# Audio tower: row routing and the sends moved to other slots, projections spread over six slots

## The chip, the cores and the metric

One Trainium2 chip, one core of it. The metric is the device time of one launch in microseconds (us). A run is one execution; a kernel's time is the median of its runs. One more execution is recorded by the profiler, and all rows below come from it.

## The reference, cut to what matters

32 rows of audio become 250 tokens of width 192 each. Two parts of the reference are touched.

The integer attention of layer 0 projects the normalised tokens, rounds the result to 8 bits twice (once with one scale for all of q, k and v, then with a scale for each), and rounds the scores to 8 bits as well. The scale of that last rounding needs the largest and the least score of the whole tensor, so the kernel goes through all rows once for these alone:

```python
qkv = jnp.einsum('bnc,oc->bno', x, fq_weight(w_qkv)) + b_qkv
qkv, _ = fq_act(qkv)
q, _ = fq_act(qkv[:, :, :C]); k, _ = fq_act(qkv[:, :, C:2 * C]); v, _ = fq_act(qkv[:, :, 2 * C:])
attn = jnp.einsum('bhnd,bhmd->bhnm', q, k) * attn_scale
attn, kv_scale = fq_act(attn)                 # 12 heads, 250 x 250 scores each
```

The mixture of experts of layer 0 takes the two best of 8 experts for each token, behind an ordinary softmax attention and a layer norm:

```python
h2 = _ln(x, ln2_g, ln2_b).reshape(B * S, D)
logits = h2 @ gate_w + gate_b
wts, sel = jax.lax.top_k(logits, TOPK)        # the kernel gives each choice a slot of its expert
```

## The kernel before, in words

The kernel runs pass after pass; within a pass each engine has its own instruction stream, written out by hand, and the engines wait for one another by semaphores. `rows_deep(eng, step, depth)` calls a step function once for each row that enters the pipeline, with the rows at several depths of it; from the `depth // 2 * 2`-th step on it is a hardware loop of two steps per turn. Steps before that and at the end have some of the rows missing (None).

**quantise_pass** (lines 704 to 903) has three rows in flight: `a` is projected by TensorE, `r` is quantised by ScalarE and VectorE, and `b1` has its scores computed and reduced. A step has six slots, one for each pair of heads. In a slot TensorE computes the scores of a pair (`scores`, L796: eight matmuls in bf16, two PSUM buffers, so pair p waits until pair p-2 is reduced) and VectorE reduces them twice (`pair`: L870 the row maxima, L871 the least). Between the scores TensorE does the projections of row `a`: in slots 1, 2 and 3 two of the six head groups each (`project_heads`, L346 and L347, four f32 matmul instructions for each group), in slot 4 the values of both halves of the row (`project_values`, L352 and L353); slots 0 and 5 have scores alone. ScalarE then reads all six groups from PSUM in one instruction (L829, `x1`) and the values in another (L830, `v1`); before it may do so it rescales row `r` (L823 to L825). VectorE rounds row `r` a first time at the start of a step (`first_quantiser`, L851, L853) and a second time behind pair 2 (`second_quantiser`, L859 to L862, which releases the scores of the row's next step through `qk_ready`), and ends a step with four small instructions (`row_end`, L876 to L881). TensorE's next projection waits until `x1` was read (`x1_done`), its values until `v1` was (`v1_done`).

**softmax_attention_pass** (lines 1443 to 2056) has eight rows in flight (`l, a, n0, b1 ... b5`) and again six slots. In a slot TensorE does scores of two rows (`scores`: L1641 forward, which VectorE reduces in L1942, `row_top`; L1649 turned, which ScalarE reads). The forward scores have one PSUM buffer, so those of slot s wait for the `row_top` of slot s-1 (`top_done`). The rest of a step goes between these. What the change touches:

- In slot 0 TensorE projects row `b4` out (L1736, L1738) and, just ahead of it, counts the experts chosen by row `b5` (`ranks`, L1727, L1728, into columns 448 to 479 of `ps_c`; the counts up to each token in `ps_low`, of the whole tile in `ps_sum`). VectorE in slot 0: `residual(b4)` (L1987 to L1992, with the statistics of layer norm 3) and then `assign(b5)` (L2023 to L2030), six small instructions that turn the counts into slot numbers. Only then comes the `row_top` of slot 1.
- In slot 1 VectorE normalises row `b4` into `zn` (L209), once the transfers that read this buffer two rows before have landed (`sent`). TensorE turns `zn` in slot 2 (L330), over the whole of `ps_c`.
- In slots 1 to 4 VectorE takes row `a` through layer norms 1 and 2 (`stage_a`); slot 2 has `norm_apply` (L209, `ax`), slot 4 makes `z` (L1969), which needs the inverse root of norm 2.
- GpSimd does in every step: the inverse roots of norm 3 (row `b4`) and norm 1 (row `a`), two indirect transfers of row `b5` (`send(b5, 0)`, L1913), the inverse root of norm 2, two more transfers (`send(b5, 1)`). An inverse root is L190; a transfer waits for `slots_ready`.
- SyncE stores slots and weights of row `b5` at the end of its step (L1607, L1608), behind the store of `hx`.

Of the kernel before, what the change touches and what calls it, by code (L numbers as in the profile page):

```python
# [21 lines left out]
ALU = mybir.AluOpType  # L22
# [681 lines left out]
def quantise_pass(nc, io, keep):  # L704


    with ExitStack() as stack:
# [22 lines left out]
        stored = [c.sem(f"stored{u}") for u in range(2)]  # L730
        max_stored = [c.sem(f"max_stored{u}") for u in range(2)]
        qkv_ps = c.sem("qkv_ps")
        x1_done = c.sem("x1_done")
# [39 lines left out]
        @block.tensor  # L773
        def _(pe):
            pe.wait_ge(inited, 1)

            def project(r, n):

                if n < 3:
                    if n == 0:  # L780
                        pe.wait_ge(xnT_in[r.u], r.k * 16 + 16)
                        pe.wait_ge(x1_done, r.b + 1)
                    for m in (2 * n, 2 * n + 1):
                        project_heads(nc, ps_qk, keep["wqkv"], xnT[:, r.u], m, m)
                else:
                    pe.wait_ge(v1_done, r.b + 1)
                    project_values(nc, ps_v, keep["wqkv"], xnT[:, r.u]).then_inc(qkv_ps, 1)

            def scores(r, p):
                if p == 0:  # L790
                    pe.wait_ge(qk_ready, r.b + 1)
                pe.wait_ge(pair_done, r.b * PAIRS + (p + 1))
                for e in range(2):
                    g, at = (2 * p + e) // 4, HPB * ((2 * p + e) % 4)
                    for t in range(2):
                        last = nc.tensor.matmul(ps_s[0:TR, p % 2, e, t, 0:S], qk[at:at + HPB, r.u, g, t * TR:t * TR + TR],  # L796
                                                qk[at:at + HPB, r.u, GROUPS + g, :], start=True, stop=True)
                last.then_inc(scores_ps, 1)

            def step(a, r, b1):  # L800
                for p in range(PAIRS):
                    if b1 is not None:
                        scores(b1, p)
                    if a is not None and 1 <= p < 5:
                        project(a, p - 1)

            rows_deep(pe, step, 3)

        @block.scalar
        def _(act):  # L810
            act.sem_inc(x1_done, 1)
            act.sem_inc(v1_done, 1)
# [7 lines left out]
            def step(a, r, b1):  # L820
                if r is not None:
# [4 lines left out]
                                         bias=magic[0:TR, :]).then_inc(x2_ready, 1)  # L826
                if a is not None:
                    act.wait_ge(qkv_ps, a.b + 1)
                    nc.scalar.activation(x1[:], ps_qk[:, :, 0:S], ACT.Identity, scale=inv1, bias=magic[:]).then_inc(x1_done, 1)  # L829
                    nc.scalar.activation(v1[0:TR], ps_v[0:TR, :, 0:D], ACT.Identity, scale=par(keep, "inv1", TR),  # L830
# [11 lines left out]
        def _(dve):  # L842
# [5 lines left out]
            def first_quantiser(r):  # L848

                dve.wait_ge(x1_done, r.b + 2)  # L850
                nc.vector.tensor_scalar(i1[:], x1[:], par(keep, "top1"), MAGIC, ALU.min, ALU.subtract)  # L851
# [34 lines left out]
            def step(a, r, b1):  # L886
                if r is not None:
                    first_quantiser(r)
                if b1 is not None:
                    ch.start(b1.b * per_row + ahead)  # L890
                for p in range(PAIRS):
                    if b1 is not None:
                        pair(b1, p)
                    if r is not None and p == 2:
                        second_quantiser(r)
# [547 lines left out]
def softmax_attention_pass(nc, io, keep, expert_weights):  # L1443
# [15 lines left out]
    with ExitStack() as stack:  # L1459
# [96 lines left out]
        routing = c.sem("routing")  # L1556
        placing = c.sem("placing")
        chain_a = c.sem("chain_a")
        chain_c = c.sem("chain_c")
# [337 lines left out]
        def _(pool):  # L1897
# [33 lines left out]
        def _(dve):  # L1931
# [65 lines left out]
            def choose(r, n):  # L1997
# [17 lines left out]
                else:  # L2015
                    nc.vector.tensor_tensor(mask[0:TR], hot[0:TR, 0], hot[0:TR, 1], ALU.add).then_inc(mask_ready, 1)
                    assert chr_.n == per_row

            def assign(r):
# [4 lines left out]
                ch.link(nc.vector.tensor_tensor(rank[0:TR], filled[0:TR], ps_low[0:TR], ALU.add))  # L2024
                ch.of(nc.vector.tensor_tensor(filled[0:TR, 0], filled[0:TR, 1], ps_sum[0:TR, 1], ALU.add))
                ch.of(nc.vector.tensor_tensor(work[0:TR], hot[0:TR], rank[0:TR].unsqueeze(1).to_broadcast([TR, 2, 2, EXPERTS]),
# [5 lines left out]
            def step(l, a, n0, b1, b2, b3, b4, b5):  # L2032
                for s in range(PAIRS):
# [1308 lines left out]
```

## Time and profile before

| what | us |
|---|---|
| median of 3 runs | 4861.14 (4858.63 to 4865.66) |
| the profiled execution | 4864.32 |
| its span (first to last instruction) | 4862.3 |
| TensorE busy (matmul) | 3444.7 (71%) |
| VectorE busy | 2746.0 (56%) |
| ScalarE busy | 1878.4 (39%) |
| GpSimd busy | 677.0 (14%) |
| granted TensorE clock, mean over the span | 0.736 of full |

The quantising pass lies between 439.5 us and 1075 us of the span: there TensorE is busy for 530.13 us, VectorE for 533.38 us and ScalarE for 149.66 us. The softmax attention pass has its first `row_top` at 1990.2 us and its last transfer of a row at 2825.0 us.

How to read it: times are us from the start of the span. A row of a timeline has start, duration, engine, line, operation, what it writes and reads, and, in brackets, how long its engine sat idle before it and what released it. PE is TensorE, DVE VectorE, ACT ScalarE, POOL GpSimd, SPq the queue of SyncE. A matmul's end is modelled, so the distance between two starts says more than a duration. A busy engine is not an engine at its peak: the granted clock is 0.50 in some passes and 1.00 in others.

### The profile page before, as it was taken

The numbers are of one execution on the slowest core, as the hardware profiler recorded it, in microseconds if no ns is written. First come the engines' busy times: TensorE is split into PE (matmuls) and PEld (weight loads), VectorE is DVE, ScalarE is ACT, GpSimd is POOL, SyncE is SP. The second block draws the span as 40 slices with busy tenths as digits, with TensorE's granted clock in tenths as the row PEclk, the third lists the DMA queues.
The fourth block names the chain that finished last, engine by engine and source line by source line (L and its number), as shares of the span: only waits on it lengthen the run. The fifth ranks groups of instructions, "written<-read, shape, count | busy, mean of one in ns | idle before, by whom it ended". The sixth has DMA issues, their size and how long they took to land. (4 is left out here: it accounts for less than half of the span.)

```text
span 4862.3 us, 78117 instructions
## 1 busy us (share of the span) xinstructions
PE 3444.7 (71%) x22417; PEld 2449.5 (50%) x22418; DVE 2746.0 (56%) x6196; ACT 1878.4 (39%) x3711; POOL 677.0 (14%) x666
## 2 busy tenths in 40 slices
PE   3997888857888862588888859999737750029940
PEld 2665555533333322355555548888726640029940
DVE  3666888888999986477777632222146527002222
ACT  1111222218888862255555425555312210015520
POOL 1000000000000000023233210000047400230024
PEclk9998555555555555699999979999967655559975
DMA  2111111110011002322222221111244331321134
GB/s 82 47 44 36 38 34 35 34 35 27 28 33 33 28 28 84 136 68 71 73 72 72 63 48 47 48 47 48 38 118 123 109 89 75 50 65 49 51 90 134
DMA packets 334105, 295.38 MB, mean 61 GB/s; under 512 B 152769, under 2 KB 303984, under 8 KB 333381
## 3 DMA queue, kind: packets, MB, share of 16 engines
q1 hardware_dynamic: 292277, 244.05, 17.3%
q0 software_dynamic: 36864, 37.31, 3.2%
q10 hardware_dynamic: 4880, 13.03, 0.7%
q8 instruction: 38, 0.62, 0.1%
q14 instruction: 46, 0.38, 0.0%
HBM read 159.51 MB, written 133.97 MB: 60 GB/s over the span
## 5 line engine op out<-in xcount | busy, mean ns | idle before, releaser
L2340 PE MATMUL experts_ps_o<-weights_w,experts_gT 128*128 x2424 | 447.6, 335 | 0.0
L2380 ACT ACTIVATE experts_gT<-experts_ps_h,experts_w1s 128x128 f32<-128x128 f32 x1212 | 335.3, 375 | 288.8 <-PE experts_ps_h L2331 288.8
L2340 PEld LDWEIGHTS experts_ps_o<-weights_w,experts_gT 128*128 128x128 f32 x2424 | 388.3, 190 | 24.4
L2446 DVE TENSOR_TENSOR experts_out<-experts_ps_o,weights_b 128x192 f32<-128x192 f32 x202 | 72.3, 358 | 570.5 <-PE experts_ps_o L2340 570.5
L2441 DVE COPY experts_w1s<-weights_w 128x1158 f32 x202 | 154.6, 765 | 377.4 <-ACT experts_gT L2380 192.4
L2373 ACT ACTIVATE experts_xT<-experts_ps_x,weights_gb 128x128 f32<-128x128 f32 x404 | 163.3, 455 | 515.0 <-PE experts_ps_x L2317 515.0
L1942 DVE TENSOR_REDUCE fattn_top<-fattn_ps_s 125x4 f32<-125x1000 f32 x192 | 230.5, 1201 | 161.0 <-PE fattn_ps_s L1641 158.3
L2327 PE MATMUL experts_ps_h<-experts_xT,experts_w1s 128*128 128x128 f32 x2424 | 308.5, 277 | 0.0
L1818 ACT ACTIVATE fattn_pT<-fattn_ps_t 125x1000 f32<-125x1000 f32 x192 | 192.9, 1004 | 252.7 <-PE fattn_ps_t L1649 252.6
L2327 PEld LDWEIGHTS experts_ps_h<-experts_xT,experts_w1s 128*128 128x128 f32 x2424 | 289.0, 193 | 0.6
L870 DVE TENSOR_REDUCE quant_row_max<-quant_ps_s 125x4 f32<-125x1000 f32 x192 | 229.6, 1196 | 70.8 <-PE quant_ps_s L796 70.8
L2316 PE MATMUL experts_ps_x<-kept_ident,experts_x 128*128 128x128 f32 x202 | 59.4, 294 | 288.3 <-DMA experts_x<-slotted 285.6
L1641 PE MATMUL fattn_ps_s<-fattn_kT,fattn_qT 32*125 32x250 f32 x1536 | 218.7, 402 | 60.3 <-DVE fattn_top L1942 34.4
L1231 DVE SCALAR_TENSOR_TENSOR isoft_e<-isoft_sq,kept_par,isoft_pw 125x1000 f32<-125x1000 f32 x192 | 241.0, 1255 | 12.4 <-DVE isoft_acc L1255 10.3
L1119 ACT ACTIVATE isoft_kn<-isoft_k,kept_par 125x1000 int16<-125x1000 int16 x192 | 216.9, 1130 | 74.7 <-DVE isoft_k L1214 74.7
L1064 PE MATMUL isoft_ps_oT<-isoft_e,isoft_vf 125*32 125x250 f32 x1536 | 181.9, 624 | 84.8 <-DVE isoft_e L1231 82.7
L871 DVE TENSOR_REDUCE quant_least<-quant_ps_s 125x1 f32<-125x1000 f32 x192 | 228.9, 1192 | 0.0
L346 PE MATMUL quant_ps_qk<-quant_xnT,kept_wqkv 96*128 96x250 f32 x384 | 209.8, 649 | 18.1 <-DMA quant_xnT<-xnT 15.0
L1124 ACT ACTIVATE isoft_sq<-isoft_rem,kept_par 125x1000 f32<-125x1000 int16 x192 | 215.8, 1124 | 3.3 <-DVE isoft_rem L1225 3.3
L1649 PE MATMUL fattn_ps_t<-fattn_qT,fattn_kT 32*125 32x250 f32 x1536 | 216.2, 399 | 0.8 <-ACT fattn_pT L1818 0.7
L1045 PE MATMUL isoft_ps_s<-isoft_maxT,isoft_chooser 36*125 (+1 forms) x384 | 209.3, 646 | 5.5 <-issue 2.7
L1113 ACT ACTIVATE isoft_t<-isoft_ps_s,kept_par 125x1000 int16<-125x1000 f32 x192 | 209.6, 1092 | 2.3 <-PE isoft_ps_s L1051 1.8
(427 smaller groups left out, 7365.3 us busy)
## 6 DMA issues: line engine op xcount, KB each, us to landing
experts_x<-slotted SPq DMA_DIRECT2D x202, 96.0 KB, 1.9
slot_out<-experts_out SPq DMA_DIRECT2D x202, 96.0 KB, 1.6
qk<-quant_qk SPq DMA_DIRECT2D x32, 375.0 KB
isoft_qk<-qk SPq DMA_DIRECT2D x32, 375.0 KB
hxl<-fattn_ax SPq DMA_DIRECT2D x32, 375.0 KB
fattn_cx<-hxl SPq DMA_DIRECT2D x32, 375.0 KB
weights_w<-in_w SPq DMA_DIRECT2D x16, 579.0 KB, 12.5
weights_w<-in_w SPq DMA_DIRECT2D x16, 576.0 KB, 13.4
```

Of the source, the lines that this page charges most:

```text
L346: nc.tensor.matmul(ps[:, slot, 0:S], w[0:DH, 0, m * 128:m * 128 + 128], xT[0:DH, 0, :], start=True, stop=False)
L870: ch.of(nc.vector.tensor_reduce(row_max[0:TR, r.u, 4 * p:4 * p + 4], s_, AX.X, ALU.max))
L871: nc.vector.tensor_reduce(least[0:TR, p:p + 1], s_, AX.XYZ, ALU.min).then_inc(pair_done, 1)
L1119: nc.scalar.activation(kn[0:TR, p % 2], k[0:TR, p % 2], ACT.Copy, scale=par(keep, "n_step", TR)).then_inc(kn_done, 1)
L1124: nc.scalar.activation(sq[0:TR, p % 2], rem[0:TR, p % 2], ACT.Square, bias=par(keep, "b_half", TR)).then_inc(sq_ready, 1)
L1231: nc.vector.scalar_tensor_tensor(e_[0:TR, slot(r, p)], sq[0:TR, p % 2], par(keep, "c_rest", TR), pw[0:TR, slot(r, p)].bitcast(BF16), ALU.a ...
L1641: last = nc.tensor.matmul(ps_s[0:TR, e, i, 0:S], qT[at:at + HPB, r.u, g, i * TR:i * TR + TR], kT[at:at + HPB, r.u, g, :], start=True, stop ...
L1649: last = nc.tensor.matmul(ps_t[0:TR, e, i, 0:S], kT[at:at + HPB, r.u, g, i * TR:i * TR + TR], qT[at:at + HPB, r.u, g, :], start=True, stop ...
L1942: nc.vector.tensor_reduce(top[0:TR, r.u, :, 2 * (p % 2):2 * (p % 2) + 2, p // 2].rearrange("p t h -> p h t"), ps_s[0:TR, :, :, 0:S], AX.X, ...
L2327: nc.tensor.matmul(ps_h[:, r.u, i % 2, at:at + SLOTS], w1s[:, r.u, i * 128:i * 128 + 128], xT[:, r.u, 0, :], start=(i < 2), stop=False, sk ...
L2340: last = nc.tensor.matmul(ps_o[:, r.u, 0:D], gT[:, r.u, i, :], w2[:, bass.ds(e, 1), i, :].squeeze(1), start=(i == 0), stop=(i == HC - 1))
L2380: last = nc.scalar.activation(gT[:, r.u, i, :], ps_h[:, r.u, i % 2, at:at + SLOTS], ACT.Gelu, bias=w1s[:, r.u, W1_BIAS + i:W1_BIAS + i + 1])
```

## The change

In the quantising pass TensorE now projects one head group in every slot, slots 0 to 5, instead of two in slots 1 to 3; the first half of the values follows the group of slot 3 and the second half that of slot 5. ScalarE reads groups 0 to 3 as soon as these are done (new semaphore `q_ps`) and groups 4 and 5 with the values behind slot 5; `x1_done` thus counts two for each row. VectorE's first quantiser moves from the start of the step to behind pair 1, its second from behind pair 2 to behind pair 4.

In the softmax attention pass VectorE copies the 32 counts to SBUF in slot 0 (new tile `counts`, new semaphore `counts_ready`), and the six instructions of `assign` run in slot 2, behind `stage_a`, from that copy. GpSimd issues all four transfers of row `b5` behind the inverse root of norm 2.

```diff
 def project(r, n):
-    if n < 3:
-        if n == 0:
-            pe.wait_ge(xnT_in[r.u], r.k * 16 + 16)
-            pe.wait_ge(x1_done, r.b + 1)
-        for m in (2 * n, 2 * n + 1):
-            project_heads(nc, ps_qk, keep["wqkv"], xnT[:, r.u], m, m)
-    else:
+    if n == 0:
+        pe.wait_ge(xnT_in[r.u], r.k * 16 + 16)
+        pe.wait_ge(x1_done, r.b * 2 + 1)
+    if n == 4:
+        pe.wait_ge(x1_done, r.b * 2 + 2)
+    last = project_heads(nc, ps_qk, keep["wqkv"], xnT[:, r.u], n, n)
+    if n == 3:
+        last.then_inc(q_ps, 1)
         pe.wait_ge(v1_done, r.b + 1)
-        project_values(nc, ps_v, keep["wqkv"], xnT[:, r.u]).then_inc(qkv_ps, 1)
+    if n in (3, 5):
+        t, w = n // 5, keep["wqkv"]
+        nc.tensor.matmul(ps_v[0:TR, t, 0:D], xnT[0:DH, r.u, 0, t * TR:t * TR + TR], w[0:DH, 0, QK:QKV], start=True, stop=False)
+        last = nc.tensor.matmul(ps_v[0:TR, t, 0:D], xnT[:, r.u, 1, t * TR:t * TR + TR], w[0:DH + 1, 1, QK:QKV], start=False, stop=True)
+    if n == 5:
+        last.then_inc(qkv_ps, 1)
...
-                    if a is not None and 1 <= p < 5:
-                        project(a, p - 1)
+                    if a is not None:
+                        project(a, p)
...
-                    act.wait_ge(qkv_ps, a.b + 1)
-                    nc.scalar.activation(x1[:], ps_qk[:, :, 0:S], ACT.Identity, scale=inv1, bias=magic[:]).then_inc(x1_done, 1)
+                    act.wait_ge(q_ps, a.b + 1)
+                    nc.scalar.activation(x1[:, 0:4], ps_qk[:, 0:4, 0:S], ...).then_inc(x1_done, 1)
+                    act.wait_ge(qkv_ps, a.b + 1)
+                    nc.scalar.activation(x1[:, 4:6], ps_qk[:, 4:6, 0:S], ...).then_inc(x1_done, 1)
...
-                if r is not None:
-                    first_quantiser(r)
                 for p in range(PAIRS):
                     if b1 is not None:
                         pair(b1, p)
-                    if r is not None and p == 2:
+                    if r is not None and p == 1:
+                        first_quantiser(r)
+                    if r is not None and p == 4:
                         second_quantiser(r)
...
+        counts = c.sb("counts", [128, 2, 2, EXPERTS])
...
-                if b5 is not None:
-                    send(b5, 0)
                 if a is not None:
                     inverse_root(nc, pool, ln2, a.b)
                 if b5 is not None:
+                    send(b5, 0)
                     send(b5, 1)
...
+            def take_ranks(r):
+                dve.wait_ge(ranks_ps, r.b + 1)
+                nc.vector.tensor_copy(counts[0:TR].rearrange("p k t e -> p (k t e)"), ps_c[0:TR, 448:480]).then_inc(counts_ready, 1)
+
             def assign(r):
-                dve.wait_ge(ranks_ps, r.b + 1)
+                dve.wait_ge(counts_ready, r.b + 1)
                 ...
-                ch.link(nc.vector.tensor_tensor(filled[0:TR, 1], filled[0:TR, 0], ps_sum[0:TR, 0], ALU.add))
+                ch.link(nc.vector.tensor_tensor(filled[0:TR, 1], filled[0:TR, 0], counts[0:TR, 1, 0], ALU.add))
                 ...
                     if s == 0 and b5 is not None:
+                        take_ranks(b5)
+                    if s == 2 and b5 is not None:
                         assign(b5)
```

## Rows read from the trace of the kernel before

**Rows 1.** Busy time by window: stretch, length, busy us (instructions) of each engine, PEclk granted, DMA.

```profile
500.00:1040.00 540.00, 471.71 (x1561) 318.28 (x1559) 462.21 (x581) 129.91 (x139) 0.00 (x0) 0.50 0.11 35
2130.00:2710.00 580.00, 513.05 (x5122) 331.43 (x5124) 430.75 (x1339) 306.80 (x574) 173.29 (x168) 1.00 0.26 72
```

**Rows 2.** Timeline of the quantising pass, TensorE: start, duration, instruction, idle before it.

```profile
711.39 0.68 PE L796 MATMUL quant_ps_s<-quant_qk 32*125 32x250 bf16 x4 [2.40 <-DVE quant_least L871]
...
719.93 0.68 PE L796 MATMUL quant_ps_s<-quant_qk 32*125 32x250 bf16 x4
...
721.53 1.04 PE L347 MATMUL quant_ps_qk<-quant_xnT,kept_wqkv 97*128 97x250 f32 x2
...
723.20 1.04 PE L347 MATMUL quant_ps_qk<-quant_xnT,kept_wqkv 97*128 97x250 f32 x2
...
724.17 0.68 PE L796 MATMUL quant_ps_s<-quant_qk 32*125 32x250 bf16 x4
...
724.78 1.00 PE L352 MATMUL quant_ps_v<-kept_wqkv,quant_xnT 96*125 96x192 f32 x2
...
727.63 0.69 PE L796 MATMUL quant_ps_s<-quant_qk 32*125 32x250 bf16 x8
...
750.26 0.68 PE L796 MATMUL quant_ps_s<-quant_qk 32*125 32x250 bf16 x4 [2.40 <-DVE quant_least L871]
```

**Rows 3.** Timeline of the same steps, VectorE and ScalarE.

```profile
711.37 0.18 DVE L876 TENSOR_REDUCE quant_ext<-quant_row_max 125x1 f32<-125x24 f32 x1
...
713.34 1.19 DVE L870 TENSOR_REDUCE quant_row_max<-quant_ps_s 125x4 f32<-125x1000 f32 x1
...
719.98 0.61 DVE L859 TENSOR_SCALAR quant_qk<-quant_x,kept_par 128x750 bf16<-128x750 f32 x1
...
721.34 1.20 DVE L870 TENSOR_REDUCE quant_row_max<-quant_ps_s 125x4 f32<-125x1000 f32 x1
...
727.74 1.60 ACT L829 ACTIVATE quant_x<-quant_ps_qk,kept_magic,kept_par 128x1500 f32<-128x1500 f32 x1 [11.77 <-PE quant_ps_v L353]
```

**Rows 4.** Busy time by window, start of the quantising pass (columns as in rows 1).

```profile
439.50:445.50 6.00, 5.96 (x14) 4.86 (x15) 0.00 (x0) 0.00 (x0) 0.00 (x0) 0.50 0.01 3
446.00:449.00 3.00, 3.00 (x18) 2.79 (x16) 0.00 (x0) 0.00 (x0) 0.00 (x0) 1.00 0.00 0
```

**Rows 5.** Timeline of one step of the softmax attention pass, VectorE and TensorE.

```profile
2226.92 0.15 DVE L2023 TENSOR_TENSOR kept_filled<-kept_filled,fattn_ps_c 125x8 f32<-125x8 f32 x1
...
2227.94 1.20 DVE L1942 TENSOR_REDUCE fattn_top<-fattn_ps_s 125x4 f32<-125x1000 f32 x1
...
2229.06 0.66 DVE L209 TENSOR_SCALAR fattn_zn<-fattn_x,fattn_n_mv,fattn_n_rstd 125x192 f32<-125x192 f32 x2
...
2229.28 0.48 PE L1641 MATMUL fattn_ps_s<-fattn_kT,fattn_qT 32*125 32x250 f32 x2 [1.30 <-DVE fattn_top L1942]
...
2231.92 0.66 DVE L209 TENSOR_SCALAR fattn_ax<-fattn_ax,fattn_n_mv,fattn_n_rstd 125x192 f32<-125x192 f32 x2
...
2233.83 1.20 DVE L1942 TENSOR_REDUCE fattn_top<-fattn_ps_s 125x4 f32<-125x1000 f32 x1 [1.24 <-PE fattn_ps_s L1641]
...
2236.06 0.17 DVE L2054 COPY fattn_logits<-fattn_ps_c 125x16 f32<-125x16 f32 x1
```

**Rows 6.** Waits between 2200 and 2600 us: who waited for whom, total us, times, longest.

```profile
PE fattn_ps_s L1641 <- DVE fattn_top L1942: 21.0, 17, 1.3
```

**Rows 7.** Timeline of the same step: GpSimd, SyncE's queue, the next step's zn.

```profile
2231.91 1.25 POOL L1913 DMA_INDIRECT slotted<-fattn_zn,fattn_slots  x1 [0.29 <-issue]
...
2236.24 0.72 POOL L190 TENSOR_TENSOR fattn_n_rstd<-fattn_n_ve,fattn_n_half 125x2 f32<-125x2 f32 x1 [1.59 <-DVE fattn_n_ve L202]
...
2237.53 0.27 SPq L1607 DMA_DIRECT2D slots<-fattn_slots  x1
...
2253.14 0.66 DVE L209 TENSOR_SCALAR fattn_zn<-fattn_x,fattn_n_mv,fattn_n_rstd 125x192 f32<-125x192 f32 x2
```

**Rows 8.** The transfers of L1913: time from issue to landing.

```profile
DMA to landing us min/median/max: 3.4/5.5/8.2
```

More of the change, by code:

```diff
@@ L731, in quantise_pass @@
         max_stored = [c.sem(f"max_stored{u}") for u in range(2)]
+        q_ps = c.sem("q_ps")
         qkv_ps = c.sem("qkv_ps")
@@ L777, in project @@
             def project(r, n):
-                if n < 3:
-                    if n == 0:
-                        pe.wait_ge(xnT_in[r.u], r.k * 16 + 16)
-                        pe.wait_ge(x1_done, r.b + 1)
-                    for m in (2 * n, 2 * n + 1):
-                        project_heads(nc, ps_qk, keep["wqkv"], xnT[:, r.u], m, m)
-                else:
-                    pe.wait_ge(v1_done, r.b + 1)
-                    project_values(nc, ps_v, keep["wqkv"], xnT[:, r.u]).then_inc(qkv_ps, 1)
+                if n == 0:
[6 more added lines that the diff above has]
+                    last.then_inc(q_ps, 1)
+                    pe.wait_ge(v1_done, r.b + 1)
+                if n in (3, 5):
+                    t, w = n // 5, keep["wqkv"]
+                    nc.tensor.matmul(ps_v[0:TR, t, 0:D], xnT[0:DH, r.u, 0, t * TR:t * TR + TR], w[0:DH, 0, QK:QKV],
+                                     start=True, stop=False)
+                    last = nc.tensor.matmul(ps_v[0:TR, t, 0:D], xnT[:, r.u, 1, t * TR:t * TR + TR], w[0:DH + 1, 1, QK:QKV],
+                                            start=False, stop=True)
+                if n == 5:
+                    last.then_inc(qkv_ps, 1)
             def scores(r, p):
@@ L810, in _ @@
         def _(act):
-            act.sem_inc(x1_done, 1)
+            act.sem_inc(x1_done, 2)
             act.sem_inc(v1_done, 1)
@@ L827, in step @@
                 if a is not None:
+                    act.wait_ge(q_ps, a.b + 1)
+                    nc.scalar.activation(x1[:, 0:4], ps_qk[:, 0:4, 0:S], ACT.Identity, scale=inv1, bias=magic[:])\
+                        .then_inc(x1_done, 1)
                     act.wait_ge(qkv_ps, a.b + 1)
-                    nc.scalar.activation(x1[:], ps_qk[:, :, 0:S], ACT.Identity, scale=inv1, bias=magic[:]).then_inc(x1_done, 1)
+                    nc.scalar.activation(x1[:, 4:6], ps_qk[:, 4:6, 0:S], ACT.Identity, scale=inv1, bias=magic[:])\
+                        .then_inc(x1_done, 1)
                     nc.scalar.activation(v1[0:TR], ps_v[0:TR, :, 0:D], ACT.Identity, scale=par(keep, "inv1", TR),
@@ L848, in first_quantiser @@
             def first_quantiser(r):
-                dve.wait_ge(x1_done, r.b + 2)
+                dve.wait_ge(x1_done, r.b * 2 + 4)
                 nc.vector.tensor_scalar(i1[:], x1[:], par(keep, "top1"), MAGIC, ALU.min, ALU.subtract)
@@ L1557, in softmax_attention_pass @@
         placing = c.sem("placing")
+        counts_ready = c.sem("counts_ready")
         chain_a = c.sem("chain_a")
@@ L2017, in choose @@
                     assert chr_.n == per_row
+            def take_ranks(r):
+                dve.wait_ge(ranks_ps, r.b + 1)
+                nc.vector.tensor_copy(counts[0:TR].rearrange("p k t e -> p (k t e)"), ps_c[0:TR, 448:480])\
+                    .then_inc(counts_ready, 1)
             def assign(r):
-                dve.wait_ge(ranks_ps, r.b + 1)
+                dve.wait_ge(counts_ready, r.b + 1)
                 ch = Chain(dve, placing)
                 ch.start(r.b * 5)
-                ch.link(nc.vector.tensor_tensor(filled[0:TR, 1], filled[0:TR, 0], ps_sum[0:TR, 0], ALU.add))
-                ch.link(nc.vector.tensor_tensor(rank[0:TR], filled[0:TR], ps_low[0:TR], ALU.add))
-                ch.of(nc.vector.tensor_tensor(filled[0:TR, 0], filled[0:TR, 1], ps_sum[0:TR, 1], ALU.add))
+                ch.link(nc.vector.tensor_tensor(filled[0:TR, 1], filled[0:TR, 0], counts[0:TR, 1, 0], ALU.add))
+                ch.link(nc.vector.tensor_tensor(rank[0:TR], filled[0:TR], counts[0:TR, 0], ALU.add))
+                ch.of(nc.vector.tensor_tensor(filled[0:TR, 0], filled[0:TR, 1], counts[0:TR, 1, 1], ALU.add))
                 ch.of(nc.vector.tensor_tensor(work[0:TR], hot[0:TR], rank[0:TR].unsqueeze(1).to_broadcast([TR, 2, 2, EXPERTS]),
```

## The prediction, made before the changed kernel was run

> **What bounds the kernel now.** I read the busy time by window first, then the timelines of one step of each of the two passes, then the waits.
>
> In the quantising pass TensorE runs at a granted clock of 0.50, its lower level of 1.2 GHz, and is busy 471.7 of 540 us (87%); VectorE is busy 462.2 of them (86%) [rows 1]. Neither is full, so the two hand the step to each other. The reader is to see that in the distance between two equal scores: two steps take 750.26 - 711.39 = 38.87 us, so one takes 19.44, and TensorE sits idle for 2.40 us ahead of each of these two scores until VectorE's last reduction is done [rows 2]. VectorE by itself needs less: three pairs take 719.98 - 713.34 = 6.64 us, six 13.28; the row's end and the first quantiser together 713.34 - 711.37 = 1.97; the second quantiser 721.34 - 719.98 = 1.36. That is 16.6 us [rows 3]. The other 2.8 us it waits for scores, because in slots 1 to 3 TensorE puts two head groups between two scores and takes 724.17 - 719.93 = 4.24 us for it [rows 2], where VectorE needs 2.21 for a pair. ScalarE is idle for 11.77 us at a time [rows 3].
>
> In the softmax attention pass TensorE is at the full clock of 1.00 (2.4 GHz) and busy 513.1 of 580 us (88%), VectorE 430.8 (74%) [rows 1]. TensorE sets the step, and its longest wait stands in one place: the scores of slot 2 come 1.30 us late, released by VectorE's `row_top` of slot 1 [rows 5], 17 times in 400 us and 21.0 us in all [rows 6]. That `row_top` starts at 2227.94, right behind the six instructions of `assign`, which began at 2226.92 [rows 5].
>
> **The change in the quantising pass.** Nothing is removed; the same matmuls are spread. A slot with one group costs the slot with two less one group. One group lies between the two rows of L347, 723.20 - 721.53 = 1.67, so 4.24 - 1.67 = 2.57 us. Values cost 727.63 - 724.78 = 2.85 us, a half 1.43 [rows 2]. Slots 0, 1, 2 and 4 take 4 x 2.57 = 10.28, slots 3 and 5 take 2 x (2.57 + 1.43) = 8.00: TensorE's step is 18.28 us of unbroken work. It could be 18.0, if the values join the projection without a gap: the last matmul ahead of scores takes 724.17 - 723.20 = 0.97 where one in the stream takes 1.67 / 2 = 0.83, and there are two such joins. It could be 18.5, if the new waits (`x1_done` in slot 4, `v1_done` now in slot 3) each cost a restart of the 0.1 to 0.2 us seen there. I take 18.3, since the loop's own turn comes on top.
>
> Does TensorE then wait for anyone? Laid out from the step's start, the scores stand at 0, 2.6, 5.1, 7.7, 11.7 and 14.3. VectorE reduces a pair in 2.21 and has the first quantiser (under 1.97) behind pair 1 and the second (1.36) behind pair 4; it ends pairs 0 to 4 at about 3.0, 5.5, 9.0, 11.2 and 14.6 and pair 5 at 18.2, and needs only 16.6 of the 18.3. Each score waits for the pair two before it and finds it done over 2 us earlier. The second quantiser is done at 16.0, ahead of the next step's scores at 18.3; if it came later than that, TensorE would wait. ScalarE's read of all groups takes 1.60 [rows 3]; now two thirds of it follow slot 3's group and the rest slot 5, and its first user (the first quantiser) comes two pairs, 4.4 us, later. Behind ScalarE's added wait on `q_ps` stand only these reads and the next step's rescaling, which waits for the first quantiser anyway; the 11.77 us of idle time hide it. SyncE's load of the next tokens waits for `qkv_ps`, now at the step's end; it is for the step after the next.
>
> So a step goes from 19.44 to 18.3, 1.14 us less, with 0.94 and 1.44 as ends. Of the 34 steps, 30 have projections and scores together: 30 x 1.14 = 34 us (28 to 43). In the first steps a row no longer waits for the whole read of the one before, at most 1.60 once; I take 1. Sum: 35 us.
>
> The granted clock is the soft spot. At the start of the pass TensorE did projections alone for 6.0 us at 0.50 and then had 1.00 for the next 3 [rows 4]; in the 540 us with scores between the projections it stayed at 0.50 [rows 1], though from slot 1 to the values' end (711.39 to 727.63) it hardly pauses [rows 2]. The changed step has no longer run of projections: 3.4 us at most between two scores, against 3.6 now (a slot less the 0.61 of its scores, 724.78 - 724.17). I leave the clock at 0.50. The Trainium skill (TensorE: Matmul & The Clock Gate, Part 1) says that the throttled state is the default and that activity releases it; by that rule the filled engine would rise to 1.00, which is rival 1. The trace of this pass, 87% busy at 0.50, does not bear it out.
>
> **The change in the softmax attention pass.** In slot 0 VectorE loses `assign`, 2227.94 - 2226.92 = 1.02 us, and gains the copy of 32 counts. No row has this copy; the one of 16 logits from the same PSUM bank takes 0.17 [rows 5], the small sum from it 0.15. I take 0.17 (0.10 to 0.20, as operations overlap by some hundredths). `row_top` of slot 1 starts 0.85 us earlier, and so do the scores of slot 2: 0.45 of the 1.30 stays. TensorE itself was free at 2229.28 - 1.30 = 2227.98, so nothing else holds it.
>
> `assign` now stands in slot 2 between `norm_apply` of row a (2231.92, 0.66 us) and the `row_top` of slot 3, ahead of which VectorE idles 1.24 us for TensorE's scores [rows 5]. 1.02 fits with 0.22 to spare. Without that cover every step would lose up to 1.02, and `row_top` of slot 3 and the logits behind it (2236.06) would be late next. The added wait on `counts_ready` is for VectorE's own copy of microseconds before.
>
> GpSimd's queue: the first two transfers (1.25 us each, about 0.3 between) move behind the inverse root of norm 2, which ends at 2236.24 + 0.72 = 2236.96 and waited for VectorE, not for the transfers (idle 1.59) [rows 7]. So the root gains nothing, and the four transfers fill 2237.2 to 2243.1; GpSimd's next work is the root of norm 3, a step later. SyncE stores the slots at 2237.53 [rows 7]; they now exist at about 2233.6, so it does not wait. 27 steps have rows n0, b4 and b5 together: 27 x 0.85 = 23 us (0 to 24).
>
> The transfers now run beside `z` and the choice of experts. In the trace the `norm_apply` at 2231.92 lies wholly inside a transfer (2231.91 to 2233.16 [rows 7]) and takes 0.66, as at 2229.06 without one [rows 5]; I cost it at nothing. The Trainium skill (SBUF — State Buffer, "SBUF: two separate sides") says that a two-port VectorE operation and a GpSimd operation exclude each other for a whole instruction. These rows do not show it; what it would do here is rival 2.
>
> **Sum.** 35 + 23 = 58 us. The profiled execution took 4864.3 (span 4862.3), 3.2 above the median of 4861.1. From 4864.3 the sum gives 4806; against the median 4803, which is the forecast. Its own range is 4794 to 4816.
>
> **Rivals** (times against the median).
>
> 1. *The clock rises in the quantising pass.* Then VectorE bounds the step with 16.7: 30 x (19.44 - 16.7) = 82 us, in all 106, 4755. For it: TensorE gets busier. Against it: [rows 1, 4] as above.
> 2. *VectorE's `z` is held up by a transfer.* One transfer, 1.25 us, in each of 27 steps: 34 us back, 4837. Against it: the two equal 0.66 [rows 5].
> 3. *The softmax gain is swallowed.* `assign` takes more than its 0.22 of spare cover, or the scores of slot 2 find another wait. 35 us stay, 4826. For it: the cover is thin.
> 4. *TensorE's step is nearer 18.9 than 18.3*, by joins and waits that no row has. 17 + 23 = 40, 4821.
> 5. *The change doesn't do what it says*: TensorE was the limit all along, and idle moves elsewhere. 4861. Against it: 2.40 us of idle in each step [rows 2].
> 6. *Slower: the buffer `zn` is still being read.* VectorE overwrites it one step later and waits for the transfers. The fourth now starts at 2237.2 + 3 x 1.55 = 2241.9 and lands 5.5 later, 2247.4, at worst 8.2, 2250.1 [rows 8]; the next `zn` is at 2253.14 - 0.85 = 2252.3 [rows 7]. The margin is 4.9. It decides from landings of 10.4 us on; to end 0.2% (10 us) slower, each of 27 steps must lose (58 + 10) / 27 = 2.5, landings of 12.9, and the time is then 4871. Against it: such a landing is not in the trace.
>
> **How the numbers follow.** Chances: forecast 0.69, rivals 1 to 6: 0.07, 0.03, 0.07, 0.05, 0.04, 0.05. The range of 4783 to 4830 holds the forecast with its ends and rivals 3 and 4; rivals 1, 2, 5 and 6 (0.19) lie outside. A difference of 0.2%, 10 us, is about what a measurement of this kernel can tell from none. Faster: 0.69 + 0.07 + 0.03 + 0.07 + 0.05 = 0.91; same 0.04; slower 0.05.
>
> **What would show it.** In the quantising pass: equal scores 18.0 to 18.5 us apart, no `DVE quant_least` ahead of them, VectorE waiting about 1.7 us a step, PEclk 0.50. In the other: the wait ahead of the scores of slot 2 down from 1.30 to about 0.45, the `row_top` of slot 3 still released by TensorE, steps 0.85 shorter, no VectorE wait at `zn`. The prediction is wrong if the quantising step stays above 18.8, if PEclk there is 1.00, or if `assign` pushes the `row_top` of slot 3.

## The result: 4790.6 us, a little more gained than forecast

The changed kernel takes 4790.55 us (median of 4 runs, 4786.76 to 4795.31), the kernel before 4863.4 beside it: a ratio of 0.9851, with a 95% interval of 0.9834 to 0.9868. The forecast was 4803 with a range of 4783 to 4830; the narrower range of its own sum, 4794 to 4816, does not hold the result. The profiled execution took 4788.98 us, 75.3 below the 4864.3 of before, where the sum had been 58.

Busy time by window of the changed kernel, in the middle of the two passes (columns as in [rows 1], and the rows that answer to it):

```profile
500.00:1000.00 500.00, 493.99 (x1544) 312.75 (x1544) 461.52 (x586) 138.52 (x166) 0.00 (x0) 0.50 0.12 38
2080.00:2640.00 560.00, 514.98 (x5139) 333.16 (x5137) 434.73 (x1369) 310.57 (x577) 172.10 (x168) 1.00 0.26 75
```

TensorE went from 87% to 99% busy in the quantising pass, at the same clock of 0.50, and from 88% to 92% in the softmax attention pass at 1.00. The quantising pass, from its first to its last computing instruction, shrank from 636.7 to 587.4 us, 49.3 less; the softmax attention pass from 854.8 to 829.3, 25.5 less. All the rest of the span went from 3370.7 to 3370.4.

**The quantising step.** Timeline of TensorE in one step of the changed kernel (answers to [rows 2]): the scores L805 of pair 0 with the group behind them, the group of slot 5 with half of the values, and the scores of pair 0 a step later.

```profile
703.72 0.68 PE L805 MATMUL quant_ps_s<-quant_qk 32*125 32x250 bf16 x4
704.33 1.20 PE L346 MATMUL quant_ps_qk<-quant_xnT,kept_wqkv 96*128 96x250 f32 x2
...
719.47 1.04 PE L347 MATMUL quant_ps_qk<-quant_xnT,kept_wqkv 97*128 97x250 f32 x2
720.30 0.85 PE L791 MATMUL quant_ps_v<-kept_wqkv,quant_xnT 96*125 96x192 f32 x2
720.94 0.85 PE L793 MATMUL quant_ps_v<-kept_wqkv,quant_xnT 97*125 97x192 f32 x2
721.72 0.68 PE L805 MATMUL quant_ps_s<-quant_qk 32*125 32x250 bf16 x4
```

721.72 - 703.72 = 18.00 us, with no idle time on any row between; the values start 0.83 behind the last projection, as one projection behind the other does. VectorE is now the one that waits, twice a step, 0.53 and 0.86 us (timeline of VectorE, answers to [rows 3]):

```profile
704.98 1.20 DVE L883 TENSOR_REDUCE quant_row_max<-quant_ps_s 125x4 f32<-125x1000 f32 x1 [0.53 <-DVE quant_acc L894]
...
716.02 1.20 DVE L883 TENSOR_REDUCE quant_row_max<-quant_ps_s 125x4 f32<-125x1000 f32 x1 [0.86 <-PE quant_ps_s L805]
```

The row's end marks whole rows. Where `quant_ext` is written, in the kernel before and then in the changed one (number of instructions, shortest/median/longest ns, first and last start):

```profile
L876 DVE TENSOR_REDUCE quant_ext<-quant_row_max x32: 178/178/179, 478.1 to 1072.4; 125x1 f32<-125x24 f32 x32
```
```profile
L889 DVE TENSOR_REDUCE quant_ext<-quant_row_max x32: 178/178/179, 471.6 to 1022.8; 125x1 f32<-125x24 f32 x32
```

From the first to the last it is 594.3 us before and 551.2 after: 43.1 less. Of these, 27 steps of 18.00 for 19.43 give 38.6, and the first two, of 16.65 and 17.65 us, give 4.6 (the last two give 0.1 back). In those first two VectorE catches up with TensorE: it is busy for 17.79 of the 18 us from 470 on, against 16.64 from 506 on. The other 6.2 us were won ahead of the first row's end (41.2 us into the pass before, 35.0 after).

**The softmax step.** VectorE and TensorE in one step of the changed kernel (answers to [rows 5]):

```profile
2154.83 0.18 DVE L2035 COPY fattn_counts<-fattn_ps_c 125x32 f32<-125x32 f32 x1
2154.93 1.19 DVE L1956 TENSOR_REDUCE fattn_top<-fattn_ps_s 125x4 f32<-125x1000 f32 x1
...
2159.47 0.16 DVE L2042 TENSOR_TENSOR kept_filled<-kept_filled,fattn_counts 125x8 f32<-125x8 f32 x1
...
2160.80 1.20 DVE L1956 TENSOR_REDUCE fattn_top<-fattn_ps_s 125x4 f32<-125x1000 f32 x1 [0.24 <-PE fattn_ps_s L1656]
...
2166.66 1.11 DVE L1983 TENSOR_SCALAR fattn_z<-fattn_ax,fattn_n_mv,fattn_n_rstd 125x192 f32<-125x192 f32 x4
...
2178.24 0.18 DVE L2035 COPY fattn_counts<-fattn_ps_c 125x32 f32<-125x32 f32 x1
...
2201.41 0.18 DVE L2035 COPY fattn_counts<-fattn_ps_c 125x32 f32<-125x32 f32 x1
```

Two steps take 2201.41 - 2154.83 = 46.58, one 23.29; before it was 24.21, by the same reading of `row_top`. The copy holds the next instruction up by 0.10 us. The six of `assign` lie ahead of the `row_top` of slot 3, which still has 0.24 us to spare. The wait ahead of the scores of slot 2, summed over 400 us (answers to [rows 6]; who waited for whom, total us, times, longest):

```profile
PE fattn_ps_s L1656 <- DVE fattn_top L1956: 5.2, 17, 0.4
```

It is 0.31 us a step now, and was 21.0 / 17 = 1.24.

### The profile page after: what moved, and what is told of

The parts are those of the page before. It is cut to its first block and busy times, and to the rows that moved or that the text cites. A ratio compares the mean times of both kernels' runs of the same rounds, so it can differ in the third digit from the quotient of the medians.

```text
span 4787.2 us, 78273 instructions
## 1 busy us (share of the span) xinstructions
PE 3473.1 (73%) x22417; PEld 2445.9 (51%) x22418; DVE 2748.0 (57%) x6228; ACT 1892.0 (40%) x3743; POOL 676.6 (14%) x666
## 5 line engine op out<-in xcount | busy, mean ns | idle before, releaser
L346 PE MATMUL quant_ps_qk<-quant_xnT,kept_wqkv 96*128 96x250 f32 x384 | 222.6, 682 | 15.0 <-DMA quant_xnT<-xnT 15.0
```

The lines of the kernel that those rows point to most:

```text
L346: nc.tensor.matmul(ps[:, slot, 0:S], w[0:DH, 0, m * 128:m * 128 + 128], xT[0:DH, 0, :], start=True, stop=False)
```

## The experiments

Medians stand beside the 4790.6 of the changed kernel. The ratios in brackets are to the kernel before, run again beside each group of experiments (medians of 4862.3 to 4866.6). Runs of an edited kernel lie up to some 11 us from their median, so for small edits I also read the length of a step in the profile, where undisturbed steps, taken two at a time as the loop runs them, agree to 0.1 us.

**Each half alone.** The changed kernel with the old softmax attention pass, and with the old quantising pass (edits: the function of the one pass taken from the kernel before).

> Quantising pass as changed, softmax attention pass as before. Theory (two separate gains): the quantising pass alone is 49 us shorter in the profile (636.7 to 587.4, steps of 18.0 for 19.44), so 4863 - 49 = 4814, the softmax step stays at 24.2. Rival (the passes act on one another, by the state in which one leaves the clock): outside 4808 to 4820.

> Softmax attention pass as changed, quantising pass as before. Theory (two separate gains): 25 us less (854.8 to 829.4 in the profile, steps of 23.28 for 24.21), so 4838, quantising steps at 19.44. Rival (the passes act on one another): outside 4832 to 4844; 4863 if the gain was all of the first pass.

Measured 4818.1 (ratio 0.9903, 0.9888 to 0.9918) and 4842.8 (0.9951, 0.9935 to 0.9967), both where expected. In the first the quantising pass takes 587.5 us and the other 857.1, in the second 636.6 and 829.7. By the lengths of the passes the halves don't touch each other. The medians say less: 44 and 20 us less than the kernel before, 64 together where both edits gave 73, with some 7 us of uncertainty on each.

**Which edit shortens the quantising step?** First the quantisers put back to their old places, the projections left spread:

```diff
             def step(a, r, b1):
+                if r is not None:
+                    first_quantiser(r)
...
-                    if r is not None and p == 1:
-                        first_quantiser(r)
-                    if r is not None and p == 4:
+                    if r is not None and p == 2:
                         second_quantiser(r)
```

> As changed, but the first quantiser stands at the start of the step again and the second behind pair 2; the projections stay in six slots. Theory (TensorE sets the step): VectorE waits about 0.5 us for ScalarE's read behind slot 5, has 16.8 + 0.5 of 18.0 to do, and TensorE's scores of slot 2 find pair 0 reduced 0.2 us before: steps stay at 18.0 to 18.2, 4790 to 4797. Rival (the quantisers' place carries the gain): steps of 18.6 or more, over 4808.

Measured 4796.0 (0.9863, 0.9847 to 0.9879); the step is 18.00 us still and TensorE busy 496.24 of 500 us. Where the quantisers stand decides nothing of the step; what is left is the spread of the projections and the split of ScalarE's read.

Then one read of all six groups by ScalarE, as before, behind slot 5 (`x1_done` counts one for each row again):

```diff
-                    act.wait_ge(q_ps, a.b + 1)
-                    nc.scalar.activation(x1[:, 0:4], ps_qk[:, 0:4, 0:S], ...).then_inc(x1_done, 1)
                     act.wait_ge(qkv_ps, a.b + 1)
-                    nc.scalar.activation(x1[:, 4:6], ps_qk[:, 4:6, 0:S], ...).then_inc(x1_done, 1)
+                    nc.scalar.activation(x1[:], ps_qk[:, :, 0:S], ...).then_inc(x1_done, 1)
```

> As changed, but ScalarE reads all six groups in one instruction behind slot 5, as before, and TensorE's first projection waits for it. Theory (the split read is needed to keep TensorE filled): the read ends about 1.8 us after slot 5, TensorE wants it 0.6 us after: 1.2 us a step, steps of 19.2, 30 x 1.2 = 36 us, 4827. Rival (the spreading alone carries the gain): 4790.

Measured 4832.4 (0.994, 0.9923 to 0.9958). One step of its timeline, ScalarE's read, the next row's first projection and that of a step later:

```profile
707.92 1.60 ACT L837 ACTIVATE quant_x<-quant_ps_qk,kept_magic,kept_par 128x1500 f32<-128x1500 f32 x1 [8.78 <-PE quant_ps_v L791]
```
```profile
709.58 1.20 PE L346 MATMUL quant_ps_qk<-quant_xnT,kept_wqkv 96*128 96x250 f32 x2 [1.14 <-ACT quant_x L837]
...
728.79 1.20 PE L346 MATMUL quant_ps_qk<-quant_xnT,kept_wqkv 96*128 96x250 f32 x2 [1.14 <-ACT quant_x L837]
```

TensorE waits 1.14 us for the read in each step, and the step is 728.79 - 709.58 = 19.21. With projections in all six slots no slot is left in which the read is free. The split in two reads is worth 1.2 us a step: without it the spread brings almost nothing.

**Is TensorE really the limit?** VectorE got one more instruction a row, behind the second quantiser; it writes a buffer that nobody reads.

```diff
+                nc.vector.tensor_scalar(spare[:], x2[:], par(keep, "top_q"), MAGIC, ALU.min, ALU.subtract)\
+                    .then_inc(spare_done, 1)
```

> As changed, and VectorE does one more instruction over the whole row behind the second quantiser (1500 columns to a tile that nobody reads, about 1.0 us). Theory (TensorE sets the step of 18.0, VectorE needs 16.8): 17.8 still fits, steps of 18.0 to 18.1, 4790 to 4795. Rival (VectorE is as much the bound): 30 x 1.0 = 30 us, 4820.

Measured 4796.7 (0.9854, 0.9839 to 0.9869), 1.7 above what was expected. VectorE's busy time rose, the step stayed at 18.00 from the sixth on (busy time by window):

```profile
500.00:1000.00 500.00, 495.55 (x1550) 313.22 (x1549) 484.61 (x613) 136.94 (x165) 0.00 (x0) 0.50 0.12 38
```

VectorE is busy for 23.1 us more in these 500, which is 0.83 a step, and gave them out of its two waits of 0.53 and 0.86.

The other way round, TensorE got one group more: that of slot 5 is projected twice, the second time over the first.

```diff
+                if n == 5:
+                    project_heads(nc, ps_qk, keep["wqkv"], xnT[:, r.u], n, n)
                 last = project_heads(nc, ps_qk, keep["wqkv"], xnT[:, r.u], n, n)
```

> As changed, and TensorE projects the group of slot 5 twice, to the same place. Theory (TensorE is the bound, at 1.2 GHz): 1.67 us more in each step, steps of 19.67, 32 x 1.67 = 53 us (half of it in the two steps at the high clock), 4842. Rival (VectorE or a loop of waits sets the step, TensorE has slack): less than 25 us.

Measured 4814.4 (0.9898, 0.988 to 0.9916): 24 us more and not 50. Row ends of this kernel, and its busy time by window (PEclk is the third number from the end):

```profile
714.76 0.18 DVE L891 TENSOR_REDUCE quant_ext<-quant_row_max 125x1 f32<-125x24 f32 x1
734.43 0.18 DVE L891 TENSOR_REDUCE quant_ext<-quant_row_max 125x1 f32<-125x24 f32 x1
754.10 0.18 DVE L891 TENSOR_REDUCE quant_ext<-quant_row_max 125x1 f32<-125x24 f32 x1
771.66 0.18 DVE L891 TENSOR_REDUCE quant_ext<-quant_row_max 125x1 f32<-125x24 f32 x1
789.64 0.18 DVE L891 TENSOR_REDUCE quant_ext<-quant_row_max 125x1 f32<-125x24 f32 x1
```
```profile
740.00:752.00 12.00, 12.00 (x38) 7.50 (x37) 10.97 (x14) 3.70 (x4) 0.00 (x0) 0.50 0.00 0
...
756.00:764.00 8.00, 5.93 (x36) 3.75 (x34) 8.00 (x9) 3.17 (x6) 0.00 (x0) 1.00 0.09 24
...
766.00:800.00 34.00, 34.00 (x106) 21.96 (x107) 30.67 (x40) 8.39 (x11) 0.00 (x0) 0.50 0.13 40
```

At 0.50 the step is 734.43 - 714.76 = 19.67, and that is 18.00 + 1.67, one group: each microsecond given to TensorE is paid in full, as the theory said. But here the clock rose to 1.00 for some 10 us, behind the doubled group at 752 to 754, and the two steps that it touches took 17.56 and 17.98 us only. This came again every third or fourth step; the mean clock over 500 us is 0.57. By its time alone, 24 us, this run would count for the rival, which had said less than 25; it is the steps of 19.67 that decide for TensorE. The expected time fell because it left the clock at 0.50.

**Fewer slots with projections.** Of the 2.57 us of a slot with one group, 0.61 go to the scores and 1.67 to the group; the remaining 0.29 lie at the two joins between them, so five runs of projections instead of six should be shorter:

```diff
-                last = project_heads(nc, ps_qk, keep["wqkv"], xnT[:, r.u], n, n)
+                for m in ((0,), (1, 2), (3,), (), (4, 5))[n]:
+                    last = project_heads(nc, ps_qk, keep["wqkv"], xnT[:, r.u], m, m)
...
+                if n == 3:
+                    pe.wait_ge(v1_done, r.b + 1)
+                    project_values(nc, ps_v, keep["wqkv"], xnT[:, r.u])
```

> As changed, but the projections stand in five slots: one group in slots 0 and 2, two in slots 1 and 4, the values in slot 3, nothing in slot 5, so that the scores of pair 5 and of the next row's pair 0 follow one another. Theory (TensorE sets the step, and each change between scores and projections costs it about 0.3 us): steps of 17.4 to 17.6 for 18.0, 30 x 0.5 = 15 us less, 4776. Rival (two groups between two scores starve VectorE as they did before): steps of 18.0 or more, 4790 or above.

Measured 4786.8 (0.9833, 0.9819 to 0.9846). The step is 718.74 - 701.13 = 17.61 us, and TensorE waits for VectorE again (timeline of TensorE):

```profile
701.13 0.68 PE L802 MATMUL quant_ps_s<-quant_qk 32*125 32x250 bf16 x4 [0.43 <-DVE quant_least L881]
...
718.74 0.68 PE L802 MATMUL quant_ps_s<-quant_qk 32*125 32x250 bf16 x4 [0.36 <-DVE quant_least L881]
```

The pass takes 577.7 us, 9.7 less, and the median is only 3.7 lower. Part of that is the comparison: the kernel before stood at 4866.6 beside these runs and at 4863.4 beside the changed kernel, and by the two ratios (0.9833 and 0.9851) the gain is 9 us, with some 10 either way. In the profiled run the softmax attention pass is 1.7 longer and the rest of the span 5.9; nothing was changed there, and over all profiles that rest lies between 3368 and 3377 us.

Neither time of the expectation came. The step did, at its upper end, and both sides had a part in it: without its wait TensorE's step would be about 17.2, so the joins saved more than was said (two pairs of scores back to back take 716.34 - 715.65 = 0.69 us, and 2 x 0.61 apart), and VectorE takes some 0.4 of that back, as the rival had it.

**Is the sends' move free?** The transfers back in their old place, `assign` in slot 2 as changed:

```diff
+                if b5 is not None:
+                    send(b5, 0)
                 if a is not None:
                     inverse_root(nc, pool, ln2, a.b)
                 if b5 is not None:
-                    send(b5, 0)
                     send(b5, 1)
```

> As changed, but two of the four transfers stand between the inverse roots of norm 1 and norm 2 again, as before. Theory (their place is worth nothing): the slots come 2 us later than the root of norm 1, so the root of norm 2 starts about 0.6 us late, but z needs it only some 2.7 us after its end: 4790, steps of 23.3. Rival (the root is what the step waits for): each of 27 steps up to 0.6 longer, 4807.

Measured 4801.9 (0.9881, 0.9865 to 0.9898), between the two. The steady step is 23.55 us, 0.26 more, or 7 us over 27 steps; the rest of the median's 11 lies within the scatter of the runs (the profiled one took 4792.5). GpSimd and VectorE in that step (timeline):

```profile
2165.05 1.25 POOL L1928 DMA_INDIRECT slotted<-fattn_zn,fattn_slots  x1 [2.93 <-DVE fattn_slots L2050]
2166.61 1.19 POOL L1928 DMA_INDIRECT slotted<-fattn_zn,fattn_slots  x1 [0.30 <-issue]
2167.82 0.73 POOL L190 TENSOR_TENSOR fattn_n_rstd<-fattn_n_ve,fattn_n_half 125x2 f32<-125x2 f32 x1
2168.78 1.25 POOL L1928 DMA_INDIRECT slotted<-fattn_zn,fattn_slots  x1 [0.22 <-issue]
2170.33 1.28 POOL L1928 DMA_INDIRECT slotted<-fattn_zn,fattn_slots  x1 [0.30 <-issue]
```
```profile
2170.18 1.43 DVE L1984 TENSOR_SCALAR fattn_z<-fattn_ax,fattn_n_mv,fattn_n_rstd 125x192 f32<-125x192 f32 x4
2171.20 0.41 DVE L2020 TENSOR_REDUCE fattn_best<-fattn_logits 125x2 f32<-125x16 f32 x1
```

The root waits behind the transfers, yet `z` does not wait for it: the root ends at 2168.55, `z` starts at 2170.18. What costs is `z` itself, 1.43 us instead of 1.11, and `best` behind it: both end at 2171.61, and so does the fourth transfer (2170.33 + 1.28). `z` is written in four pieces a step; in 24 of the 32 steps the fourth takes 0.63 us, where it takes 0.31 in the changed kernel, and in nearly all of them it ends within 0.004 us of a transfer's end. In the changed kernel 3 of the 128 pieces are so long, in the kernel before none. A transfer holds `z` up here, for 0.3 us and not for a whole transfer. Which piece is held goes by where in the transfer it begins. Over the profiles of all kernels here, 336 pieces of `z` begin inside a transfer and at least 0.76 us before its end: none takes more than 0.38 us. Another 119 begin between 0.69 and 0.40 us before the end: each takes 0.43 to 0.71 us and ends within 0.1 us of the transfer's end. The fourth piece here begins 0.63 us before it, the two that pass unharmed begin earlier. So the rows by which the prediction put this at nothing could not show it: that `norm_apply` began 1.24 us before its transfer's end. The Trainium skill (SBUF — State Buffer, "SBUF: two separate sides") has a VectorE operation in a two-port mode and a GpSimd operation exclude each other for a whole instruction; the 119 pieces agree with it near a transfer's end, the 336 do not, and in which mode `z` runs no run here shows.

**The sum `hx` (L2006), still ahead of the scores of slot 2.** It takes 0.47 us on VectorE and nobody needs it before the step's end. Moved to slot 3 behind the logits, or to slot 2 behind `assign` (the second is shown; the first has `s == 3`, and `keep_sum` is the line taken out):

```diff
-                nc.vector.tensor_tensor(hx[0:TR, r.u], x2[0:TR], cx[0:TR, r.u, 0], ALU.add).then_inc(hx_ready, 1)
...
+                    if s == 2 and b4 is not None:
+                        keep_sum(b4)
```

> As changed, and the sum hx of row b4 (0.46 us from start to start) leaves slot 0 for slot 3, behind the copy of the logits, where VectorE idles 1.80 us. Theory (TensorE's scores of slot 2 still wait 0.25 to 0.35 for VectorE's slot 0): that wait goes, 27 steps of 23.0 for 23.28, 7 us less than as changed, 4783. Rival (TensorE has another limit there): 4790, the wait only changes its releaser.

> As changed, and the sum hx of row b4 (0.46 us) leaves slot 0 for slot 2, behind assign. Theory (slot 2 has only 0.24 us of idle time left, its row_top of slot 3 is then late): the scores of slot 2 come up to 0.25 earlier, the row_top of slot 3 up to 0.22 later than the scores that it reads, the step stays within 0.1 of 23.28, 4788 to 4793. Rival (cover in slot 2 is not used up): as with hx in slot 3, 4783.

Measured 4786.3 (0.9843, 0.9828 to 0.9859) and 4785.2 (0.9842, 0.9828 to 0.9856). Steady steps of 23.15 and 22.98 us: 0.14 and 0.31 less. In both the wait of slot 2 is gone. In slot 3 part of that is lost again: TensorE waits 1.02 us for `att` at L1735, where it waited 0.79. The trace shows why (timeline of GpSimd and VectorE, `hx` in slot 3):

```profile
2165.13 1.01 POOL L190 TENSOR_TENSOR fattn_n_rstd<-fattn_n_ve,fattn_n_half 125x2 f32<-125x2 f32 x1 [4.71 <-DVE fattn_n_ve L202]
2167.92 1.18 POOL L1928 DMA_INDIRECT slotted<-fattn_zn,fattn_slots  x1 [0.31 <-issue]
2168.57 1.35 DVE L1983 TENSOR_SCALAR fattn_z<-fattn_ax,fattn_n_mv,fattn_n_rstd 125x192 f32<-125x192 f32 x4
```

Beside `hx` the inverse root of norm 2 takes 1.01 us instead of 0.69, so the transfers come 0.33 us later; the first piece of `z` begins 0.53 us before the end of the second (2167.92 + 1.18 = 2169.10) and is held up by it, in 24 of the 32 steps. `z` takes 1.35 us instead of 1.11, and `att` behind it is late by as much.

In slot 2 the sum costs more than the spare 0.24 and yet loses nothing:

```profile
2159.22 0.55 DVE L2009 TENSOR_TENSOR fattn_hx<-fattn_x,fattn_cx 125x384 f32<-125x384 f32 x1
2159.69 1.19 DVE L1956 TENSOR_REDUCE fattn_top<-fattn_ps_s 125x4 f32<-125x1000 f32 x1
...
2163.88 1.20 DVE L1956 TENSOR_REDUCE fattn_top<-fattn_ps_s 125x4 f32<-125x1000 f32 x1 [1.80 <-PE fattn_ps_s L1656]
```

The `row_top` of slot 3 no longer waits for TensorE, but the one behind it idles 1.80 us as ever, so the push ends there. Spare time at one instruction is not the whole cover; the next wait on the same engine adds to it.

**Together.** Five slots with each of the two places of `hx` (edits as above):

> Both: projections in five slots, and hx in slot 3 of the softmax attention pass. Theory: the two add up, 4790 - 15 - 7 = 4768. Rival: whatever one of them does not give alone is missing here too.

> Projections in five of the six slots (the quantising step was 17.60 us with them, 18.00 in the changed kernel), together with the sum of residual and routed rows in slot 2 behind assign (softmax step 22.98 there, 23.28 in the changed kernel). If the two steps stay as they were alone and the rest of the kernel stays what it is in the changed kernel: 30 x 0.40 + 27 x 0.31 = 20 us less than 4790.6, so 4770. Rival, from the two edits by themselves (medians 3.7 and 5.4 us less, though their steps came out as long as said): the passes behind take back a part, 4778 to 4786, with the steps at 17.60 and 22.98 all the same.

Measured 4784.7 (0.9829, 0.9814 to 0.9845) and 4777.4 (0.9818, 0.9797 to 0.9839; runs of 4766.5 to 4787.4). The second is the lowest median of all, though its interval overlaps that of the changed kernel. The full sums are missed by 17 and by 7 us, with a quantising step of 17.60 in both, as said. For the first the steps as they had come alone give only 30 x 0.40 + 27 x 0.14 = 16 us, 4775. In the second the softmax step is 22.98 only in part of the pass (busy time by window, and where the copy of counts starts):

```profile
2360.00:2362.00 2.00, 2.00 (x32) 1.38 (x26) 2.00 (x5) 1.15 (x2) 0.00 (x0) 1.00 0.29 72
...
2364.00:2367.00 3.00, 3.00 (x20) 1.95 (x15) 1.38 (x3) 1.00 (x1) 2.39 (x3) 0.50 0.43 141
2368.00:2386.00 18.00, 17.66 (x188) 11.65 (x187) 15.18 (x49) 11.42 (x22) 2.75 (x4) 1.00 0.21 58
```
```profile
2354.43 0.18 DVE L2034 COPY fattn_counts<-fattn_ps_c 125x32 f32<-125x32 f32 x1
2378.22 0.18 DVE L2034 COPY fattn_counts<-fattn_ps_c 125x32 f32<-125x32 f32 x1
2402.21 0.18 DVE L2034 COPY fattn_counts<-fattn_ps_c 125x32 f32<-125x32 f32 x1
```

The granted clock falls to 0.50 for some 3 us, once a step, 13 times between 2220 and 2512, and these steps take 23.9 us (2402.21 - 2354.43 = 47.78 for two). 13 x 0.9 = 12 us are lost so in the profiled run, more than the 8 by which it misses 4770; up to 0.12 us a step of that is `z`, which a transfer holds up in these steps (1.23 us). Ahead of the fall shown TensorE waited 0.72 us for VectorE's logits; a pause of 0.65 us at the same place in a later step (at 2576) was followed by no fall. Between 2080 and 2640 the changed kernel has one such fall, the kernel before, between 2130 and 2710, none.

## Why the prediction was right, and where its steps missed

The mechanism held in both passes: the waits that it named shrank or went, and the steps became shorter by that. The sizes were less good. The result lies 12 us below the forecast and, at 4790.6, below the 4794 to 4816 given as the sum's own range. That range does not follow from the terms as they stand (29 to 44 us and 0 to 24), which give 4793 to 4832.

- *TensorE's step of unbroken work, 18.3.* Mis-sized: 18.00, its lower end. The joins of the values cost no gap, the restarts of 0.1 to 0.2 us that the new waits might have cost don't appear, and the loop's own turn adds nothing once the engine is full: the steps of before alternated between 19.33 and 19.54, those of after are 18.00 each from the third to the last but two. 30 x 0.30 = 9 us more than in the sum.
- *First steps, 1 us.* The step that failed by most in proportion: 6.2 us ahead of the first row's end and 1.8 in the two steps behind it, less the 1.4 of a shorter step that the sum counts already, so some 6.6. Before, TensorE waited 1.78 and then 1.32 us for ScalarE's whole read ahead of the second and third row, so there were two such waits and not one. And the clock that [rows 4] show rising fell back to 0.50 between 453 and 456 us in the kernel before, while in the changed kernel, without those waits, it stayed at 1.00 until 465 (first wait and busy time by window in the kernel before, then busy time by window in the changed one):

```profile
451.10 0.66 PE L346 MATMUL quant_ps_qk<-quant_xnT,kept_wqkv 96*128 96x250 f32 x2 [1.78 <-ACT quant_x L829]
453.00:456.00 3.00, 3.00 (x9) 2.43 (x8) 1.02 (x2) 1.94 (x3) 0.00 (x0) 0.50 0.00 0
```

```profile
452.00:465.00 13.00, 10.94 (x62) 7.78 (x60) 10.83 (x13) 7.62 (x10) 0.00 (x0) 1.00 0.18 52
```

 The run with one read separates it: there the wait is back, the clock falls again, and the first row's end lies 40.5 us into the pass, almost as late as before.

```profile
451.01 0.66 PE L346 MATMUL quant_ps_qk<-quant_xnT,kept_wqkv 96*128 96x250 f32 x2 [1.85 <-ACT quant_x L837]
453.00:455.00 2.00, 2.00 (x6) 1.60 (x6) 0.11 (x1) 1.86 (x3) 0.00 (x0) 0.50 0.00 0
```

 The fall is in the three profiles with these waits (the third has the old quantising pass) and in none of the eleven without.
- *TensorE waits for no one, VectorE has 1.7 us to spare.* Held: 1.39 us, and the experiment with an added instruction shows that at least 0.83 of it is spare. That the split read hides in ScalarE's idle time held too, and the experiment with one read shows it to be necessary, more than the prediction said.
- *The clock stays at 0.50.* Held in the changed kernel, and rival 1 fell, though the doubled group shows it to be no idle rival: there the clock did rise, in some steps. The Trainium skill (TensorE: Matmul & The Clock Gate, Part 1) has activity release the throttle; TensorE was 98.8% busy here for 500 us and stayed at 0.50, so for this pass the measurement decides against it.
- *Copy 0.17, so 0.85 a step.* Mis-sized by the overlap: 0.10, and the step lost 0.92. 27 x 0.92 = 25 us. That the pass, with 25.5, agrees to half a microsecond is chance: with the same code it took 822.0 to 833.8 us in the profiles of the other experiments. The wait of slot 2 is down to 0.31 and not 0.45.
- *`assign` fits ahead of the `row_top` of slot 3 with 0.22 to spare.* Held: 0.24. Rival 3 fell.
- *The sends' move costs nothing.* Held in the changed kernel, `z` takes 1.11 as it is written there, and rival 2 fell as priced. Its mechanism is real at 0.3 us, as the experiment with the transfers in place shows; the changed order just misses it. What the prediction left out is that the move gains something once `assign` stands in slot 2: transfers left in place cost 0.26 us a step there, by way of `z` and not of the root.
- *Rivals 4 to 6.* The step was below 18.3, not at 18.9; the gain is there; between 2140 and 2540 us VectorE has no wait at `zn`.

Both misses went the same way, 49.3 for 35 and 25.5 for 23; the sum was 17 us too small in the profiled runs.

## What to carry to other kernels

Where two engines hand a step to each other and neither is full, lay the larger one's work out as one unbroken stream and ask what each reader of its results costs once no gap is left for it: here the spread of the projections is worth 1.4 us a step only together with the split read. A spare time read at one instruction is a lower bound, since the engine's next wait takes up what goes over. And an edit of some microseconds is judged by the length of a steady step, because the part of the span that no edit touches differs by as much from one profile to the next (3368 to 3377 us).

## What was not expected of the hardware

- TensorE stayed at 0.50 for 500 us while 98.8% busy, and rose to 1.00 for some 10 us at a time when one more group was added to a step. What decides it is open.
- In the softmax attention pass of one run the clock fell for some 3 us once a step through 13 steps, at 0.9 us each, and then no more, in the same code.
- A piece of `z` that begins 0.69 to 0.40 us before the end of a GpSimd transfer is held until that end, 119 of 119 times; one that begins inside the transfer but earlier, by 0.76 us or more, is not, 336 of 336 times. So the order of the same instructions decides whether a step pays 0.3 us or nothing.
